# Half of the image patches copied on the chip instead of loaded, and the products that use them in two halves of pixels

## The chip, the core and the metric

The kernel runs on one core of a Trainium2 chip. A core has five instruction streams that run side by side and meet at semaphores: TensorE (PE, matrix products into PSUM), VectorE (DVE), ScalarE (ACT), GpSimd (POOL) and SyncE (SP, here a queue that issues DMAs). The metric is device microseconds of one execution, the median of several.

## What is computed

The input x has 2 images of 64 channels and 16x16 pixels. Three layers follow each other: an attention over sampled neighbours, an ordinary attention, and a routed feed-forward layer. The change lies in the first one, which is this, cut down:

```python
Q, K, V = Wq @ x, Wk @ x, Wv @ x                  # per image, 4 heads of 16 channels, 256 pixels
dirs = mean(x) @ dir_W.T + dir_b                  # per head 4 directions, then scaled to length 1
off  = dirs * linspace(-0.5, 0.5, 8)              # 4 x 8 = 32 sample points per pixel and head
sK, sV = bilinear(K, pixel + off), bilinear(V, pixel + off)
o    = softmax(Q . sK / 4) @ sV                   # 32 sampled keys per pixel
x    = Wo @ groupnorm(o) + bo + x
```

## The kernel before

The image is cut into 32 blocks of 2x4 pixels (`BI`, `BJ`), in 8 rows of 4 blocks (`NI`, `NJ`). Around each block lies a window of 10x12 = 120 pixels that holds all pixels a sample can touch. The host writes these overlapping windows out, 32 x 120 values per partition, and the kernel loads them as the tile `xw` in four DMAs of 480 KB (`windows_aps`), two from SP's queue and two from ACT's. The 128 partitions are 2 images of 64 channels.

No key is sampled. Instead PE multiplies each window of x with the folded query-key vectors of the block's own 8 pixels. These vectors are the tile `qk`: PE computes `wqk` from the weights (line 395), then four products of `wqk` with x, one per head and 256 pixels wide (line 402), and the four results are copied from PSUM into `qk` with each element 8 places from the next, image 0 by DVE (line 860), image 1 by ACT (line 716). `patches(u)` (line 415) are the products of windows and `qk` for one row of 4 blocks, 8 matmuls each (the trace shows each as two instructions). Their results are copied out by `g_copy` on ACT and DVE.

Beside this runs a chain for the sample weights, the taps: sum of x on DVE, a product with `dir_W` on PE (line 407), the directions and their squared length on DVE (lines 872 to 879), logarithm and exponential on ACT (729, 731), `unit` and two `offs` on DVE (885, 888), three ACT steps `dist_x`, `dist_y`, `hat_x` (736 to 742), and `nhat_y` and `taps` on DVE (896, 899). PE turns the taps (`turned_taps`, line 430) between `patches(4)` and `patches(5)`, and shifts them between the later ones (line 438). Then follow the sampled scores (line 467), the softmax and the averages.

Every engine works through its own instructions in the order in which they are written, so an instruction that waits holds up all behind it on that engine. `keep_busy(n, ...)` issues n products of zeros on PE (line 386).

Of the kernel before, what the change touches and what calls it, by code (L numbers as in the profile page):

```python
# [40 lines left out]
P = H * W  # L41
BH = B * HEADS
# [17 lines left out]
TOP = max(1, P // 2) - 1  # L60
CHUNKS = 4
SCALE = float(HD) ** -0.5
# [23 lines left out]

def program(nc, x_d, windows_d, turned_d, qk_d, mid_d, l0_d, l1_d, ffn_d, out_d):
    ctx = ExitStack()
    with ctx:
        def sb(name, shape, dt=F32):  # L90
            return ctx.enter_context(nc.sbuf_tensor(name, shape, dt))

        def sem(name):
            return ctx.enter_context(nc.semaphore(name))
# [133 lines left out]
        wqk_ps, dir_ps = bank[0], bank[5]  # L228
        QK_BANK = (1, 2, 3, 4)
        G_BANK = (5, 6, 1, 2, 3, 4, 5, 6)  # L230
        s_ps, prt_ps, tapst_ps = (bank[1], bank[2]), (bank[1], bank[2]), bank[0]
# [35 lines left out]
        def wait_windows(eng, bi):  # L267

            eng.wait_ge(windows_loaded[bi * CHUNKS // NI], 16)

# [9 lines left out]
        def qk_copy_aps(h, b):  # L280
            rows = slice(C * b, C * b + C)
            return qk[rows, :, b, h], bank[QK_BANK[h]][rows, 0:P]

# [13 lines left out]
        def prblk_aps(half, h):  # L297
# [3 lines left out]
                    prt_ps[half][rows, 0:P].rearrange("p (b s k) -> p b s k", b=B, k=BLOCKS))  # L301

        def windows_aps(c):
            at = slice(BLOCKS // CHUNKS * c, BLOCKS // CHUNKS * (c + 1))
            return (xw[:, at, :, :].rearrange("p n r w -> p (n r w)"),
                    windows_d[:, BLOCKS // CHUNKS * WIN * c:BLOCKS // CHUNKS * WIN * (c + 1)])

# [9 lines left out]
        def _(sync):  # L317
            sync.dma_start(packs["qk"][0:C, :], qk_d).then_inc(qk_loaded, 16)
            for c in (0, 2):
                sync.dma_start(*windows_aps(c)).then_inc(windows_loaded[c], 16)  # L320
            sync.dma_start(packs["l0"][:, :], l0_d).then_inc(l0_loaded, 16)
# [25 lines left out]
        def _(pool):  # L347
# [10 lines left out]
            pool.memset(prblk[:, :, :, :, :], 0.0).then_inc(pr_zeroed, 1)  # L358
            pool.memset(wv_heads[:, :, :, :, :], 0.0).then_inc(wv_zeroed, 1)
            pool.wait_ge(wv_zeroed, 1)  # L360
            pool.wait_ge(mid_loaded, 16)
            for h in range(HEADS):
                last = pool.tensor_copy(wv_heads[:, h, :, h, :], field("mid", "wv").rearrange("p (b h d) -> p b h d", b=B, h=HEADS)[:, :, h, :])
# [16 lines left out]
        def _(pe):  # L380
            mm = nc.tensor.matmul

            def keep_busy(products, free, width=512):

                for _ in range(products):
                    mm(free[:, 0:width], idle_bf[:, :].to_broadcast([128, 128]), idle_bf[:, :].to_broadcast([128, width]),  # L386
                       start=True, stop=True)
# [12 lines left out]
            pe.wait_ge(wqk_dve, 1)  # L400
            for h in range(HEADS):
                mm(bank[QK_BANK[h]][:, 0:P], wqk[:, h, :], x[:, :], start=True, stop=True).then_inc(qk_done, 1)  # L402
                if h == 0:

                    pe.wait_ge(mid_loaded, 16)
                    pe.wait_ge(xsum_ready, 1)
                    mm(dir_ps[:, 0:BH * STRIPS * 2], xsum[:, 0:1].to_broadcast([128, 128]), field("mid", "dir_w"), start=True,
                       stop=True).then_inc(dir_done, 1)

            def window(n):  # L410
                return xw[:, n, :, :].rearrange("p r w -> p (r w)")

            keep_busy(5, bank[0])

# [28 lines left out]
            pe.wait_ge(qk_dve, HEADS)  # L443
            pe.wait_ge(dirs_ready, 1)
            patches(0)
            patches(1)
            patches(2)
            patches(3)
            patches(4)
            turned_taps()  # L450
# [252 lines left out]
        def _(act):  # L703
            act.dma_start(x[:, :], x_d).then_inc(x_loaded, 16)
            act.preload_act_table_set("natural_log_exp_and_others")
            act.dma_start(packs["mid"][:, :], mid_d).then_inc(mid_loaded, 16)
            for c in (1, 3):
                act.dma_start(*windows_aps(c)).then_inc(windows_loaded[c], 16)
            act.wait_ge(wqk_zeroed, 1)
            act.wait_ge(wqk_done, 1)  # L710
            act.activation(*wqk_copy_aps(1), ACT.Copy, scale=SCALE).then_inc(wqk_act, 1)
            act.wait_ge(qk_zeroed, 1)

            def qk_copy(h):
                act.wait_ge(qk_done, h + 1)
                act.activation(*qk_copy_aps(h, 1), ACT.Copy).then_inc(qk_act, 1)  # L716

# [131 lines left out]
        def _(dve):  # L849
# [339 lines left out]
```

## Time and profile before

| what | value |
|---|---|
| median of 3 runs | 61.66 us (61.64, 61.66, 63.54) |
| the profiled execution's own time | 62.12 us |
| its span, first to last instruction | 60.3 us |
| busy share of the span | PE 85%, PE's weight loads 61%, DVE 57%, ACT 43%, POOL 12% |
| granted TensorE clock, mean | 1.00 of full speed |

The span leaves 62.12 - 60.3 = 1.82 us outside the first and last instruction. All times within the trace are counted from the span's start. PE's matmuls are pipelined, so that a busy PE need not be a PE at its peak.

### The profile page before, as it was taken

Reading aid. Unit: us, or ns where it says so; the run is one execution under the profiler, and the core shown is the slowest. Engines: PE = TensorE matmul, PEld = TensorE weight load, DVE = VectorE, ACT = ScalarE, POOL = GpSimd, SP = SyncE. Lnnn points to the kernel's source line nnn. Section 1 sums busy time; section 2 is a strip of 40 time slices with the busy share of each in tenths; the row PEclk is TensorE's granted clock in tenths of the full one; section 3 lists DMA queues with packets and bytes.
Section 4 is the critical chain, followed back from the end, with each engine's and each line's share of the span. In section 5 each row is a group of like instructions: output and inputs, shape, how many; then the busy total and the mean of one; then the engine's idle time right before and its main releaser. Section 6 shows DMA issues by size and latency. Waiting matters only on the chain.

```text
span 60.3 us, 1918 instructions
## 1 busy us (share of the span) xinstructions
PE 51.3 (85%) x811; PEld 36.7 (61%) x816; DVE 34.4 (57%) x103; ACT 26.2 (43%) x61; POOL 7.1 (12%) x22
## 2 busy tenths in 40 slices
PE   4999978999978398989997786999889999499930
PEld 1345828987844097989956263665548799064920
DVE  1904696763659958322246505519994026999760
ACT  2602895844250736572011244330038496089600
POOL 6897000000000000000000000000000000751000
DMA  0879993575342626502700000000000000000002
GB/s 0 241 201 362 392 416 142 172 201 163 139 137 58 208 96 182 155 11 41 281 16 0 0 0 0 5 5 0 0 0 11 0 0 11 0 0 0 0 4 83
DMA packets 2752, 5.63 MB, mean 93 GB/s; under 512 B 312, under 2 KB 888, under 8 KB 2744
## 3 DMA queue, kind: packets, MB, share of 16 engines
q1 hardware_dynamic: 2168, 4.27, 22.2%
q10 hardware_dynamic: 576, 1.25, 6.0%
q8 instruction: 6, 0.10, 0.6%
q14 instruction: 2, 0.02, 0.1%
HBM read 5.39 MB, written 0.13 MB: 91 GB/s over the span
## 4 chain that ended last, share of the span: by engine, by line
PE 63%; DVE 13%; ACT 12%; issue 5%; POOL 2%; DVEq 0%; POOLq 0%; ACTq 0%
PE psum L386 8%; PE psum L422 7%; PE psum L523 7%; PE psum L494 5%; ACT qk L716 4%; PE psum L608 4%; PE psum L585 4%; PE psum L438 4%; PE psum L619 3%; PE psum L643 2%; PE psum L535 2%; POOL xn2t L369 2%; PE psum L653 2%; PE psum L395 2%; PE psum L598 2%
## 5 line engine op out<-in xcount | busy, mean ns | idle before, releaser
L386 PE MATMUL psum<-idle_bf 128*128 128x512 bf16 (+1 forms) x33 | 10.6, 423 | 1.5 <-POOL idle_bf L348 0.9
L386 PEld LDWEIGHTS psum<-idle_bf 128*128 128x128 bf16 x38 | 3.6, 106 | 5.2 <-issue 2.3
L369 POOL TENSOR_SCALAR xn2t<-t,tmv,trstd 128x64 f32<-128x64 f32 x2 | 1.1, 585 | 45.8 <-ACT trstd L821 45.8
L1000 DVE TENSOR_REDUCE spread<-psum 128x2 f32<-128x512 f32 x8 | 4.9, 685 | 1.4 <-PE psum L585 1.4
L494 PE MATMUL psum<-prblk,taps_t 128*120 128x128 f32 x32 | 4.1, 278 | 1.2 <-ACT prblk L761 1.1
L422 PE MATMUL psum<-qk,xw 128*64 128x64 f32 (+1 forms) x128 | 4.6, 223 | 0.6 <-ACT qk L716 0.6
L814 ACT ACTIVATE pe<-psum 128x512 f32<-128x512 f32 x8 | 4.1, 603 | 2.0 <-PE psum L608 2.0
L422 PEld LDWEIGHTS psum<-qk,xw 128*64 128x64 f32 (+1 forms) x128 | 4.0, 134 | 1.5 <-ACT qk L716 1.1
L494 PEld LDWEIGHTS psum<-prblk,taps_t 128*120 128x120 f32 x32 | 3.7, 183 | 1.9 <-DVE prblk L937 1.9
L619 PEld LDWEIGHTS psum<-v,pe 128*64 128x64 f32 x128 | 3.9, 138 | 0.5 <-issue 0.3
L523 PE MATMUL psum<-wf,xwt 120*64 120x32 f32 x128 | 3.9, 223 | 0.2 <-issue 0.2
L619 PE MATMUL psum<-v,pe 128*64 128x17 f32 x128 | 4.1, 211 | 0.0
L523 PEld LDWEIGHTS psum<-wf,xwt 120*64 120x64 f32 x128 | 3.8, 138 | 0.3 <-issue 0.3
L941 DVE COPY wf<-psum 120x256 f32<-120x256 f32 x4 | 1.7, 425 | 1.9 <-PE psum L494 1.8
L716 ACT ACTIVATE qk<-psum 64x256 f32<-64x256 f32 x4 | 2.3, 636 | 1.0 <-PE psum L402 1.0
L608 PE MATMUL psum<-qm,kx 32*128 32x256 f32 x32 | 2.3, 400 | 0.3 <-ACT qm L810 0.3
L850 DVE MEMSET qk<- 128x2048 f32 x1 | 1.8, 1765 | 1.2 <-PEq L1182 1.2
L438 PE MATMUL psum<-eye,taps_t 128*120 128x128 f32 x14 | 2.4, 288 | 0.0
L962 DVE COPY ox<-psum 128x256 f32<-128x256 f32 x2 | 0.8, 425 | 2.7 <-PE psum L523 2.7
L765 ACT ACTIVATE wf<-psum 120x256 f32<-120x256 f32 x4 | 1.5, 385 | 1.9 <-PE psum L494 1.9
L724 ACT ACTIVATE taps<-psum 120x512 f32<-120x512 f32 x2 | 1.2, 597 | 2.6 <-PE psum L438 2.6
L585 PE MATMUL psum<-kx,qx 32*128 32x256 f32 x32 | 2.3, 399 | 0.0
(143 smaller groups left out, 91.0 us busy)
## 6 DMA issues: line engine op xcount, KB each, us to landing
xwt<-x_turned SPq DMA_DIRECT2D x8, 240.0 KB, 2.9
xw<-x_windows SPq DMA_DIRECT2D x2, 480.0 KB, 7.8
xw<-x_windows ACTq DMA_DIRECT2D x2, 480.0 KB, 7.8
pack_ffn<-pack_ffn_dram SPq DMA_DIRECT2D x1, 481.5 KB, 3.5
pack_l<-pack_l_dram SPq DMA_DIRECT2D x1, 322.0 KB, 9.1
pack_l<-pack_l_dram SPq DMA_DIRECT2D x1, 257.0 KB, 2.9
pack_mid<-pack_mid_dram ACTq DMA_DIRECT2D x1, 135.5 KB, 2.6
x<-x_dram ACTq DMA_DIRECT2D x1, 128.0 KB, 2.3
```

The costliest lines, as they stand in the source:

```text
L369: last = pool.tensor_scalar(xn2t[:, s, 0, :], t2[:, s, 0:C], tmv[:, 0, s, 0:1], trstd[:, 0, s:s + 1], ALU.subtract, ALU.mult)
L386: mm(free[:, 0:width], idle_bf[:, :].to_broadcast([128, 128]), idle_bf[:, :].to_broadcast([128, width]), start=True, stop=True)
L422: last = mm(bank[G_BANK[u]][part, PLACES * BH * m:PLACES * BH * (m + 1)], window(n)[:, part], qk[:, PLACES * n:PLACES * n + PLACES, :, :], ...
L438: last = pe.transpose(ps[0:WIN, P * n + 128 * b:P * n + 128 * b + 128], taps_t[:, b, PAD - SHIFT[s]:PAD - SHIFT[s] + WIN], eye[:, :])
L494: last = mm(bank[W_BANK[s]][0:WIN, 128 * b:128 * b + 128], taps_t[:, b, PAD - SHIFT[s]:PAD - SHIFT[s] + WIN], prblk[:, b, s, :, :], start= ...
L523: last = mm(bank[OX_BANK[u]][part, PLACES * HEADS * m:PLACES * HEADS * (m + 1)], xwt[:, n, part], wf[:, n, :, own], start=True, stop=True)
L585: last = mm(bank[S1_BANK[b][h]][:, P * s:P * s + P], qx[lane, b, 128 * s:128 * s + 128], kx[lane, b, :], start=True, stop=True)
L608: last = mm(bank[ST_BANK[b][h]][:, P * tc:P * tc + P], kx[lane, b, 128 * tc:128 * tc + 128], qm[lane, b, :], start=True, stop=True)
L619: last = mm(o1_ps[b][part, at:at + HD + 1], pe1[:, HEADS * b + h, tc, 128 * s + 64 * j:128 * s + 64 * j + 64], v1[:, tc, HEADS * b + h, :] ...
L716: act.activation(*qk_copy_aps(h, 1), ACT.Copy).then_inc(qk_act, 1)
L814: act.activation(pe1[:, HEADS * b + h, :, :].rearrange("p c t -> p (c t)"), bank[ST_BANK[b][h]][:, :], ACT.Exp, scale=SCALE).then_inc(pe1_ ...
L1000: dve.tensor_reduce(spread[:, b, :, h, HD], bank[S1_BANK[b][h]][:, :].rearrange("p (s t) -> p s t", s=2), AX.X, ALU.max).then_inc(max_read ...
```

## The change

The first 16 blocks (4 of the 8 block rows, `COPIED`) are no longer loaded as windows. The upper 16 rows of the padded image (`TOP_ROWS`, 24 columns wide, 192 KB) are loaded once as `xp`, as the second DMA of SP's queue. The four block rows are then cut out of `xp`, 480 elements per partition each: row 0 by DVE, row 1 by ACT, rows 2 and 3 by POOL. The lower half still comes as windows, in two DMAs of 480 KB. The products with `wqk` are done for 128 pixels at a time, into eight banks, and `qk` is filled in eight copies of 128 elements on each of DVE and ACT. `patches(0)` to `patches(3)` use the first half of the pixels, `patches(4)` and later ones the second. The five products of zeros ahead of the patches are gone, and POOL's four copies into `wv_heads` wait for the first patches. The patches' banks are numbered anew.

```diff
-CHUNKS = 4
+CHUNKS = 2
+COPIED = NI // 2
+TOP_ROWS = BI * (COPIED - 1) + WI
...
-        QK_BANK = (1, 2, 3, 4)
-        G_BANK = (5, 6, 1, 2, 3, 4, 5, 6)
+        QK_BANK = ((1, 2, 3, 4), (0, 7, 6, 5))
+        G_BANK = (1, 2, 3, 4, 5, 6, 1, 2)
...
+            if bi >= COPIED:
+                eng.wait_ge(windows_loaded[(bi - COPIED) * CHUNKS // (NI - COPIED)], 16)
+            else:
+                eng.wait_ge(*((xw_dve, 1), (xw_act, 1), (xw_pool, 1), (xw_pool, 2))[bi])
...
+        def xw_copy_aps(bi):
+            part, row, col = xp[:, BI * bi:BI * bi + WI, :].ap
+            rows = xp[:, BI * bi:BI * bi + WI, :]
+            return (xw[:, NJ * bi:NJ * bi + NJ, :, :].rearrange("p n r w -> p n (r w)"),
+                    bass.AP(rows.tensor, rows.offset, [part, [BJ, NJ], row, [1, WJ]]))
...
-            for c in (0, 2):
-                sync.dma_start(*windows_aps(c)).then_inc(windows_loaded[c], 16)
+            sync.dma_start(xp[:, :, :], xp_d).then_inc(xp_loaded, 16)
+            sync.dma_start(*windows_aps(0)).then_inc(windows_loaded[0], 16)
...
+            pool.wait_ge(xp_loaded, 16)
+            for bi in (2, 3):
+                pool.tensor_copy(*xw_copy_aps(bi)).then_inc(xw_pool, 1)
             pool.wait_ge(wv_zeroed, 1)
             pool.wait_ge(mid_loaded, 16)
+            pool.wait_ge(g_done, 1)
...
-            for h in range(HEADS):
-                mm(bank[QK_BANK[h]][:, 0:P], wqk[:, h, :], x[:, :], start=True, stop=True).then_inc(qk_done, 1)
...
+            for half in range(2):
+                for h in range(HEADS):
+                    if (half, h) == (1, HEADS - 1):
+                        pe.wait_ge(dirs_ready, 1)
+                    mm(bank[QK_BANK[half][h]][:, 0:HALF], wqk[:, h, :], x[:, HALF * half:HALF * half + HALF], start=True,
+                       stop=True).then_inc(qk_done, 1)
...
-            keep_busy(5, bank[0])
...
             pe.wait_ge(qk_act, HEADS)
             pe.wait_ge(qk_dve, HEADS)
-            pe.wait_ge(dirs_ready, 1)
             patches(0)
             patches(1)
             patches(2)
             patches(3)
+            pe.wait_ge(qk_act, 2 * HEADS)
+            pe.wait_ge(qk_dve, 2 * HEADS)
             patches(4)
...
             act.activation(*wqk_copy_aps(1), ACT.Copy, scale=SCALE).then_inc(wqk_act, 1)
+            act.wait_ge(xp_loaded, 16)
+            act.activation(*xw_copy_aps(1), ACT.Copy).then_inc(xw_act, 1)
...
-            qk_copy(0)
-            qk_copy(1)
+            for h in range(HEADS):
+                qk_copy(0, h)
...
-            qk_copy(2)
-            qk_copy(3)
+            for h in range(HEADS):
+                qk_copy(1, h)
```

On DVE, from the sum of x to the taps, the program stands like this before; `norm` and `dirs` also stand for the tiles `norm2` and `dirs2`.

```order
L857 TENSOR_REDUCE xsum<-x 128x1 [waits x_loaded]
L872 SCALAR_TENSOR_TENSOR dirs<-psum,pack_mid 128x64 [waits dir_done,mid_loaded]
L875 TENSOR_TENSOR dirs<-dirs 128x64 [waits dirs_ready]
L877 TENSOR_TENSOR norm<-dirs 128x32 [waits dirs2_ready]
L879 TENSOR_SCALAR norm<-norm 128x32 [waits norm_sum]
L860 COPY qk<-psum 64x256 [waits qk_done,qk_zeroed]
L860 COPY qk<-psum 64x256 [waits qk_done] x3
L885 TENSOR_TENSOR unit<-dirs,rnorm 128x64 [waits rnorm_ready]
L888 TENSOR_TENSOR offs<-unit,pack_mid 128x256 [waits unit_ready]
L888 TENSOR_TENSOR offs<-unit,pack_mid 128x256
L896 TENSOR_SCALAR nhat_y<-dist_y 128x256 [waits disty_ready]
L899 SCALAR_TENSOR_TENSOR taps<-nhat_y,hat_x 128x256 [waits hatx_ready,haty_ready]
```

With the change, the same stretch of DVE from behind the sum of x to the second half's copies:

```order
L893 COPY xw<-xp 128x480 [waits xp_loaded]
L882 COPY qk<-psum 64x128 [waits qk_done,qk_zeroed]
L898 SCALAR_TENSOR_TENSOR dirs<-psum,pack_mid 128x64 [waits dir_done,mid_loaded]
L901 TENSOR_TENSOR dirs<-dirs 128x64 [waits dirs_ready]
L903 TENSOR_TENSOR norm<-dirs 128x32 [waits dirs2_ready]
L905 TENSOR_SCALAR norm<-norm 128x32 [waits norm_sum]
L882 COPY qk<-psum 64x128 [waits qk_done] x3
L910 TENSOR_TENSOR unit<-dirs,rnorm 128x64 [waits rnorm_ready]
L913 TENSOR_TENSOR offs<-unit,pack_mid 128x256 [waits unit_ready]
L913 TENSOR_TENSOR offs<-unit,pack_mid 128x256
L882 COPY qk<-psum 64x128 [waits qk_done] x4
```

The copy out of `xp` and the first head's copy have moved ahead of `dirs`, the other three of the first half stand where all four stood, and the second half's four stand behind `offs` and ahead of `nhat_y`.

On PE, the products with `wqk` and the first matmul of the patches (`psum<-qk,xw`) stand like this before:

```order
L402 MATMUL psum<-x,wqk 128x256 [waits wqk_dve,wqk_act,x_loaded]
L407 MATMUL psum<-pack_mid,xsum 128x64 [waits xsum_ready,mid_loaded]
L402 MATMUL psum<-x,wqk 128x256 x3
L386 MATMUL psum<-idle_bf 128x512 x5
L422 MATMUL psum<-qk,xw 64x64 [waits dirs_ready,windows_loaded0,qk_dve,qk_act]
```

and like this with the change:

```order
L423 MATMUL psum<-x,wqk 128x128 [waits wqk_dve,wqk_act,x_loaded]
L429 MATMUL psum<-pack_mid,xsum 128x64 [waits xsum_ready,mid_loaded]
L423 MATMUL psum<-x,wqk 128x128 x6
L423 MATMUL psum<-x,wqk 128x128 [waits dirs_ready]
L442 MATMUL psum<-qk,xw 64x64 [waits xw_dve,qk_dve,qk_act]
```

There are eight products of half the width in place of four, the products of zeros are gone, the last product waits for `dirs_ready`, and the first patch waits for DVE's copy of the window (`xw_dve`) in place of a DMA.

On POOL, the end of the opening memsets and the copies into `wv_heads` stand like this before:

```order
L359 MEMSET wv_heads 128x512
L363 COPY wv_heads<-pack_mid 128x2x16 [waits mid_loaded,wv_zeroed]
L363 COPY wv_heads<-pack_mid 128x2x16 x3
```

and like this with the change:

```order
L373 MEMSET wv_heads 128x512
L376 COPY xw<-xp 128x480 [waits xp_loaded]
L376 COPY xw<-xp 128x480
L381 COPY wv_heads<-pack_mid 128x2x16 [waits g_done,mid_loaded,wv_zeroed]
L381 COPY wv_heads<-pack_mid 128x2x16 x3
```

The two copies out of `xp` come in between, and the `wv_heads` copies now wait for the first patches.

## Rows read from the trace of the kernel before

**Rows 1.** The page's first line.

```profile
span 60.3 us, 1918 instructions
```

**Rows 2.** Chain of waits, whole span: start us, us, what ran.

```profile
9.35 2.52 PE psum L422 x77
...
16.87 0.60 ACT taps L724
...
30.00 1.24 PE psum L535 x32
```

**Rows 3.** DVE timeline, 0 to 24 us: start, us, engine, line, tiles, count.

```profile
5.25 0.40 DVE L857 TENSOR_REDUCE xsum<-x 128x1 f32<-128x256 f32 x1
6.42 0.22 DVE L872 SCALAR_TENSOR_TENSOR dirs<-psum,pack_mid 128x64 f32<-128x64 f32 x1 [0.77 <-PE psum L407]
...
7.25 1.99 DVE L860 COPY qk<-psum 64x256 f32<-64x256 f32 x4
9.08 0.21 DVE L885 TENSOR_TENSOR unit<-dirs,rnorm 128x64 f32<-128x64 f32 x1
9.33 0.76 DVE L888 TENSOR_TENSOR offs<-unit,pack_mid 128x256 f32<-128x256 f32 x2
10.73 0.30 DVE L896 TENSOR_SCALAR nhat_y<-dist_y 128x256 f32<-128x256 f32 x1 [0.64 <-ACT dist_y L739]
11.20 0.43 DVE L899 SCALAR_TENSOR_TENSOR taps<-nhat_y,hat_x 128x256 f32<-128x256 f32 x1 [0.17 <-ACT hat_x L742]
11.55 1.08 DVE L864 COPY g<-psum 120x256 f32<-120x256 f32 x3
```

**Rows 4.** One DVE qk copy alone, timeline at 7.2 us.

```profile
7.25 0.61 DVE L860 COPY qk<-psum 64x256 f32<-64x256 f32 x1
```

**Rows 5.** One ACT qk copy alone, timeline at 8.0 us.

```profile
8.00 0.62 ACT L716 ACTIVATE qk<-psum 64x256 f32<-64x256 f32 x1
```

**Rows 6.** ACT timeline, 0 to 24 us; in brackets idle time before.

```profile
6.23 1.23 ACT L716 ACTIVATE qk<-psum 64x256 f32<-64x256 f32 x2 [0.96 <-PE psum L402]
...
8.00 1.08 ACT L716 ACTIVATE qk<-psum 64x256 f32<-64x256 f32 x2
9.79 0.51 ACT L736 ACTIVATE dist_x<-offs,pack_mid 128x256 f32<-128x256 f32 x1 [0.70 <-DVE offs L888]
...
10.61 0.49 ACT L742 ACTIVATE hat_x<-dist_x,pack_mid 128x256 f32<-128x256 f32 x1
```

**Rows 7.** PE timeline, 0 to 24 us.

```profile
6.14 1.51 PE L402 MATMUL psum<-x,wqk 128*128 128x256 f32 x6
7.49 1.25 PE L386 MATMUL psum<-idle_bf 128*128 128x512 bf16 x5
...
11.79 0.40 PE L430 MATMUL psum<-eye,taps 108*128 108x108 f32 x2
...
21.12 1.10 PE L494 MATMUL psum<-prblk,taps_t 128*120 128x128 f32 x8 [1.05 <-ACT prblk L761]
```

**Rows 8.** Windows of 1 us: busy by engine, then PEclk, DMA share, GB/s.

```profile
20.00:21.00 1.00, 0.07 (x1) 0.00 (x0) 0.90 (x4) 0.92 (x3) 0.00 (x0) 1.00 0.61 184
```

**Rows 9.** POOL timeline, the last memset of the start.

```profile
4.52 0.53 POOL L359 MEMSET wv_heads<- 128x512 f32 x1
```

**Rows 10.** POOL groups, whole span: shapes, count, busy us, mean ns.

```profile
L369 POOL TENSOR_SCALAR xn2t<-t,tmv,trstd 128x64 f32<-128x64 f32 x2 | 1.1, 585 | 45.8 <-ACT trstd L821 45.8
L376 POOL TENSOR_TENSOR res<-t,xn2t 128x128 f32<-128x128 f32 x2 | 1.0, 496 | 0.8 <-DVE xn2t L1030 0.6
L363 POOL COPY wv_heads<-pack_mid 128x32 f32<-128x32 f32 x4 | 0.7, 212 | 0.1
```

**Rows 11.** SP's DMA queue, timeline, 0 to 4 us.

```profile
1.35 1.04 SPq L320 DMA_DIRECT2D xw<-x_windows  x2
```

**Rows 12.** DMA issues of the page: KB each, us to landing.

```profile
xw<-x_windows SPq DMA_DIRECT2D x2, 480.0 KB, 7.8
...
pack_mid<-pack_mid_dram ACTq DMA_DIRECT2D x1, 135.5 KB, 2.6
```

More of the change, by code:

```diff
@@ L84, with program @@
 }
-def program(nc, x_d, windows_d, turned_d, qk_d, mid_d, l0_d, l1_d, ffn_d, out_d):
+def program(nc, x_d, xp_d, windows_d, turned_d, qk_d, mid_d, l0_d, l1_d, ffn_d, out_d):
     ctx = ExitStack()
@@ L100, in program @@
         x = sb("x", [128, P])
+        xp = sb("xp", [128, TOP_ROWS, WP])
         packs = {n: sb(f"pack_{n}", [128, PACKS[n][1]]) for n in PACKS}
@@ L185, in program @@
         x_loaded, qk_loaded, mid_loaded = sem("x_loaded"), sem("qk_loaded"), sem("mid_loaded")
+        xp_loaded, xw_pool, xw_act, xw_dve = sem("xp_loaded"), sem("xw_pool"), sem("xw_act"), sem("xw_dve")
         windows_loaded = [sem(f"windows_loaded{c}") for c in range(CHUNKS)]
@@ L267, in wait_windows @@
         def wait_windows(eng, bi):
-            eng.wait_ge(windows_loaded[bi * CHUNKS // NI], 16)
+            if bi >= COPIED:
+                eng.wait_ge(windows_loaded[(bi - COPIED) * CHUNKS // (NI - COPIED)], 16)
+            else:
+                eng.wait_ge(*((xw_dve, 1), (xw_act, 1), (xw_pool, 1), (xw_pool, 2))[bi])
         HALVES = [slice(64 * j, 64 * j + 64) for j in range(2)]
@@ L278, in wqk_copy_aps, with qk_copy_aps @@
             return wqk[rows, :, rows], wqk_ps[rows, 0:HEADS * C].rearrange("p (h c) -> p h c", h=HEADS)
-        def qk_copy_aps(h, b):
+        def qk_copy_aps(half, h, b):
             rows = slice(C * b, C * b + C)
-            return qk[rows, :, b, h], bank[QK_BANK[h]][rows, 0:P]
+            return qk[rows, HALF * half:HALF * half + HALF, b, h], bank[QK_BANK[half][h]][rows, 0:HALF]
         def g_copy_aps(u):
@@ L301, in prblk_aps @@
                     prt_ps[half][rows, 0:P].rearrange("p (b s k) -> p b s k", b=B, k=BLOCKS))
+        def xw_copy_aps(bi):
[3 more added lines that the diff above has]
+                    bass.AP(rows.tensor, rows.offset, [part, [BJ, NJ], row, [1, WJ]]))
         def windows_aps(c):
-            at = slice(BLOCKS // CHUNKS * c, BLOCKS // CHUNKS * (c + 1))
-            return (xw[:, at, :, :].rearrange("p n r w -> p (n r w)"),
-                    windows_d[:, BLOCKS // CHUNKS * WIN * c:BLOCKS // CHUNKS * WIN * (c + 1)])
+            blocks = (BLOCKS - NJ * COPIED) // CHUNKS
+            first = NJ * COPIED + blocks * c
+            return (xw[:, first:first + blocks, :, :].rearrange("p n r w -> p (n r w)"),
+                    windows_d[:, blocks * WIN * c:blocks * WIN * (c + 1)])
         def shifted_aps(i):
@@ L400, in _ @@
             pe.wait_ge(wqk_dve, 1)
-            for h in range(HEADS):
-                mm(bank[QK_BANK[h]][:, 0:P], wqk[:, h, :], x[:, :], start=True, stop=True).then_inc(qk_done, 1)
[L403 to L408, printed above, removed]
+            for half in range(2):
[4 more added lines that the diff above has]
+                       stop=True).then_inc(qk_done, 1)
+                    if (half, h) == (0, 0):
+                        pe.wait_ge(mid_loaded, 16)
+                        pe.wait_ge(xsum_ready, 1)
+                        mm(dir_ps[:, 0:BH * STRIPS * 2], xsum[:, 0:1].to_broadcast([128, 128]), field("mid", "dir_w"), start=True,
+                           stop=True).then_inc(dir_done, 1)
             def window(n):
                 return xw[:, n, :, :].rearrange("p r w -> p (r w)")
-            keep_busy(5, bank[0])
             def patches(u):
@@ L706, in _ @@
             act.dma_start(packs["mid"][:, :], mid_d).then_inc(mid_loaded, 16)
-            for c in (1, 3):
-                act.dma_start(*windows_aps(c)).then_inc(windows_loaded[c], 16)
+            act.dma_start(*windows_aps(1)).then_inc(windows_loaded[1], 16)
             act.wait_ge(wqk_zeroed, 1)
@@ L711, in _, with qk_copy @@
             act.activation(*wqk_copy_aps(1), ACT.Copy, scale=SCALE).then_inc(wqk_act, 1)
+            act.wait_ge(xp_loaded, 16)
+            act.activation(*xw_copy_aps(1), ACT.Copy).then_inc(xw_act, 1)
             act.wait_ge(qk_zeroed, 1)
-            def qk_copy(h):
-                act.wait_ge(qk_done, h + 1)
-                act.activation(*qk_copy_aps(h, 1), ACT.Copy).then_inc(qk_act, 1)
+            def qk_copy(half, h):
+                act.wait_ge(qk_done, HEADS * half + h + 1)
+                act.activation(*qk_copy_aps(half, h, 1), ACT.Copy).then_inc(qk_act, 1)
             def g_copy(u):
@@ L857, in _, with qk_copy @@
             dve.tensor_reduce(xsum[:, :], x[:, :], AX.X, ALU.add).then_inc(xsum_ready, 1)
-            def qk_copy(h):
-                dve.wait_ge(qk_done, h + 1)
-                dve.tensor_copy(*qk_copy_aps(h, 0)).then_inc(qk_dve, 1)
+            def qk_copy(half, h):
+                dve.wait_ge(qk_done, HEADS * half + h + 1)
+                dve.tensor_copy(*qk_copy_aps(half, h, 0)).then_inc(qk_dve, 1)
             def g_copy(u):
@@ L868, in shifted_copy @@
                 dve.tensor_copy(*shifted_aps(i)).then_inc(shifted_dve, 1)
+            dve.wait_ge(xp_loaded, 16)
+            dve.tensor_copy(*xw_copy_aps(0)).then_inc(xw_dve, 1)
+            dve.wait_ge(qk_zeroed, 1)
+            qk_copy(0, 0)
             dve.wait_ge(mid_loaded, 16)
@@ L879, in _ @@
             dve.tensor_scalar(norm2[:, :], norm2[:, :], 1e-12, None, ALU.max).then_inc(norm2_ready, 1)
-            dve.wait_ge(qk_zeroed, 1)
-            for h in range(HEADS):
-                qk_copy(h)
+            for h in range(1, HEADS):
+                qk_copy(0, h)
             dve.wait_ge(rnorm_ready, 1)
@@ L894, in _ @@
             offsets(1)
+            for h in range(HEADS):
+                qk_copy(1, h)
             dve.wait_ge(disty_ready, 1)
@@ L1161 @@
         "x_dram": block_order(a["x"]).reshape(128, P),
-        "x_windows": windows.reshape(128, BLOCKS * WIN),
+        "x_padded": np.ascontiguousarray(padded[:, 0:TOP_ROWS]),
+        "x_windows": np.ascontiguousarray(windows[:, NJ * COPIED:]).reshape(128, (BLOCKS - NJ * COPIED) * WIN),
         "x_turned": np.ascontiguousarray(windows.transpose(2, 1, 0)).reshape(WIN, BLOCKS * 128),
```

## The prediction

> **What bounds the kernel now.** I read the page's first line for the span, 60.3 us [rows 1], then the chain of waits to see where the end is set. The products of the patches take the chain at 9.35 us for 2.52 us, PE then works on without a gap until 16.87, where ACT's copy of the taps takes over, and the averages' outputs stand at 30.00 [rows 2]. So the place to look at is what lets PE start at 9.35, and what would stop it later. The timeline of DVE answers the first: its four qk copies run from 7.25 to 9.24 (7.25 + 1.99), and PE's first patch starts 0.11 after that [rows 2, 3]. The chain names ACT's copies, but those end at 9.08 (8.00 + 1.08) [rows 6]; DVE's are the later ones. The second stop is the taps: they are ready at 11.63 (11.20 + 0.43) [rows 3], and PE turns them at 11.79 [rows 7], just as the first five patches end (9.35 + 2.52 = 11.87). So before the change the patches and the taps meet almost exactly, and a change that brings only one of them forward gains nothing: **the gain is how much earlier the turned taps start.** Behind that point the order of work is the old one, so what is won there should reach the end, and PE's part up to 16.87 carries it.
>
> **What the change does to the first half of qk.** Four DVE copies of 256 elements start (1.99 - 0.61) / 3 = 0.46 us apart, one alone takes 0.61 [rows 3, 4]. No row shows one of 128. If all of the cost is per element, copies of 128 start 0.23 apart and take 0.31; if none is, 0.46 and 0.61. Between them helps the dense copy of as many elements (g, line 864): three take 1.08, so with about 0.42 for one they start 0.33 apart [rows 3]. Per element DVE pays (0.43 - 0.22) / (256 - 64) = 1.1 ns by the `taps` and `dirs` rows [rows 3], which leaves 0.05 of the 0.33 as fixed. If the extra 0.13 of the strided copy goes per element the half copy's pace is 0.25, if it is fixed 0.32. I take 0.29, with a duration of 0.44. DVE makes one of the first four ahead of `dirs` and three behind the norm, which still begin at 7.25 if `dirs` isn't late. They end at 7.25 + 2 x 0.29 + 0.44 = 8.27, and PE's first patch starts at 8.27 + 0.11 = 8.38, that is 0.97 earlier than 9.35.
>
> **Is `dirs` late?** Ahead of it DVE now has the copy out of `xp` and one half copy. DVE is free at 5.65 (5.25 + 0.40) and `dirs` starts at 6.42, with 0.77 idle [rows 3]. The half copy takes 0.29 of that, so 0.48 is left. For 480 elements the nearest SBUF-to-SBUF row is `nhat_y`, 0.30 for 256 [rows 3]: scaled whole it gives 0.56, with the 0.15 that a DVE instruction costs at no elements (0.22 - 64 x 1.1 ns) it gives 0.15 + 0.15 x 480 / 256 = 0.43. At the pace of the `taps` row, 0.43 for 256, it would be 0.81. I take 0.43, which fits the hole; the ends cost 0.08 and 0.33. ACT's copy has a hole of 0.96 ahead of 6.23 [rows 6]; at `dist_x`'s 0.51 for 256 [rows 6] it is at most 0.96 and still fits.
>
> **When the source is there.** `xp` takes the place of the first window DMA, issued at 1.35 [rows 11]. The neighbouring issues landed after 2.6 us for 135.5 KB and 7.8 for 480 KB [rows 12]; between them 192 KB gives 2.6 + 56.5 x 5.2 / 344.5 = 3.45, so 4.8 us (3.95 at the first, 9.15 at the last). POOL is free at 5.05 [rows 9], ACT at 5.27 (6.23 - 0.96) and DVE at 5.65, so 4.8 costs nothing. The lower half's windows are half the bytes and aren't wanted until `patches(4)`; SP's four turned loads and the pack behind them only come earlier, with the patches they wait for.
>
> **POOL's two copies.** A memset of 512 takes 0.53 [rows 9]; a two-input add of 128 takes 0.496, or 1.86 for 480 if scaled whole; the small copy's 0.212 for 32 would scale to 3.2 and the 0.585 for 64 of the scaled subtraction to 4.4 [rows 10]. The short rows are mostly fixed cost, so the value lies near the memset: I take 0.7 each. They end at 5.05 + 1.4 = 6.45. A patch row takes 2.52 / 5 = 0.50, so `patches(2)` and `patches(3)` want theirs at 9.39 and 9.89, and 3.4 us of cover remain. The `wv_heads` copies behind them, now held for the first patches, are wanted at 30.00 [rows 2], at no cost.
>
> **The taps and the second half.** `unit` started 0.16 before the fourth copy's end [rows 3], now at 8.11; ACT's reciprocal root is ready just before 8.00, as its next copy starts there [rows 6]. `offs` follow 0.25 later, at 8.36, and take 0.34 each (0.76 - 0.42). The second half's four copies start at 9.04 and end at 9.04 + 3 x 0.29 + 0.44 = 10.35. `nhat_y` follows at 10.19. ACT makes its own four from 8.00; full ones are 1.08 - 0.62 = 0.46 apart [rows 5, 6], half ones 0.23 to 0.46, I take 0.31, so `dist_x` starts at 9.24 in place of 9.79. `hat_x` starts 0.82 later [rows 6] at 10.06 and ends at 10.55. `taps` started 0.10 after its end [rows 3, 6], so at 10.65 in place of 11.20; ACT, not DVE, is the later one, since `nhat_y` is done at 10.49. The turned taps start at 11.79 - 0.55 = 11.24.
>
> PE's own side: `patches(0)` to `(3)` run from 8.38 to 10.40, `patches(4)` waits for DVE's 10.35 + 0.11 = 10.46 and ends at 10.96, ahead of the taps. The eight products of half the width are no hold-up: six instructions of 256 columns take 1.51 [rows 7], about 0.22 each, and 128-column ones (1.10 - 0.28) / 7 = 0.12 at the weights product [rows 7]; so the seven behind the `dirs` product end near 6.14 + 14 x 0.12 + 0.28 = 8.1, and the fourth at 7.1; the wait for `dirs_ready` ahead of the last is over at 6.64 (6.42 + 0.22). Taking away the five products of zeros, 1.25 us [rows 7], frees time in which PE would wait anyway.
>
> **Sum.** 0.55 us earlier at the turned taps, carried to the end: 62.12 - 0.55 = 61.57 for the profiled execution. The median of the runs is 0.46 below that execution, so the forecast is 61.66 - 0.55 = **61.1 us**. With the paces' ends: at 0.23 and 0.31 for all copies ACT's `dist_x` starts at 8.92 and the taps come 0.87 earlier, 60.8. At 0.46 and 0.61 DVE's second half starts at 9.56 and ends at 11.55; `nhat_y` at 11.39 with its 0.30 puts `taps` at 11.7, 0.5 later, 62.2. A measurement of this kernel tells about 2% (1.2 us) from no change, so even the best end counts as the same.
>
> **Rival 1: DVE's copy stands still until POOL's two are done.** Nothing in the trace shows a DVE copy between SBUF tiles beside a POOL instruction that reads SBUF, so it can't be excluded. Then DVE's copy starts at P, where POOL ends, and `dirs` at P + 0.33 + 0.29 in place of 6.42: late by P - 5.80. With 0.7 each P is 6.45 and the delay 0.65, so the sum is 0.10 on the slow side, 61.8 us. It decides from P = 6.35, that is 0.65 a copy; at 1.86 each P is 8.77 and the loss 2.4, 64.1. If DVE gets its turn between POOL's copies, it starts at 5.75 and loses nothing. The Trainium skill, page SBUF — State Buffer, section Who interferes with whom, states this as a rule: a DVE copy in a two-port mode and a GpSimd instruction hold one port pair by turns, and the second to start waits for the whole of the first. By that rule one of POOL's copies would surely hold DVE's up; the sum would be 61.1 by one and 61.8 by both; no row of before shows the two side by side. I give the rival 0.15.
>
> **Rival 2: halving buys nothing.** If a copy of 128 costs nearly what one of 256 does, eight cost DVE up to 1.84 us more, and the taps come no earlier or 0.5 later: 61.6 to 62.2. Against it speaks that 64 elements take 0.22 and 256 take 0.43 on the same engine [rows 3]. Chance 0.15.
>
> **Rival 3: a late source.** `xp` landing like a whole window (9.15) puts `dirs` at 9.77, 3.35 late, 64.5 us; POOL at 3.2 a copy ends at 11.45, `patches(3)` and `(4)` at 12.5, 0.7 later than 11.79, 62.4. Chance 0.06.
>
> **Rival 4: PE's clock falls** without the products of zeros. PE idles from 8.1 to 8.4 and a few tenths before the turned taps. Against it: it idled 1.05 us ahead of 21.12 [rows 7], in a window with the granted clock at 1.00, the 2.4 GHz level [rows 8]. At 1.2 GHz the patches would take 2.5 us longer, 63.6. Chance 0.04.
>
> **The numbers.** 0.60 is left for the forecast, between 60.8 and 61.5. 60.7 to 62.1 holds this, most of rivals 1 and 2, and little of the rest. Faster by over 2% (below 60.4) needs a gain beyond the bound of 0.87: 0.03. Slower by over 2% (above 62.9) is rivals 3 and 4 in part and the tail of rival 1: 0.09.
>
> **What would show it.** In the changed profile: the first patch near 8.4, and DVE's half copies 0.25 to 0.32 apart; DVE's `dirs` still at 6.4 (rival 1 puts it at 7 or later); POOL's copies done before 7; ACT's `dist_x` near 9.2; the turned taps near 11.2, with PE idle a little ahead of them; behind that, the same stretches as before, moved as a whole. The prediction is wrong if the turned taps move by something else than 0.55, or if a stage behind them takes the gain back.

## The result, and the profile with the change

The changed kernel took 63.36 us (median of 5 runs, 63.18 to 63.91); the kernel before, run beside it again, 62.73 us (5 runs, 61.64 to 63.54). The ratio is 1.021 with the interval 1.017 to 1.026: some 1.3 us slower, outside the range that was forecast (whether by more than 2% the interval leaves open). (Both kernels have executions that start slower than others; the ratios leave disturbed runs out.) The profiled execution took 63.91 us with a span of 62.1, against 62.12 and 60.3 [rows 1], so 1.8 us are to be found between the two traces.

The page's table of DMA issues, which answers [rows 12]: KB each and us from issue to landing.

```profile
xw<-x_windows ACTq DMA_DIRECT2D x1, 480.0 KB, 6.6
xw<-x_windows SPq DMA_DIRECT2D x1, 480.0 KB, 7.1
...
xp<-x_padded SPq DMA_DIRECT2D x1, 192.0 KB, 6.4
pack_mid<-pack_mid_dram ACTq DMA_DIRECT2D x1, 135.5 KB, 3.2
```

The small `xp` takes nearly as long as the windows of 480 KB beside it. The chain of waits now begins with it:

```profile
1.34 6.41 DMA xp<-x_padded
8.83 0.47 DVE norm L903
```

It lands at 1.34 + 6.41 = 7.75. DVE's timeline, answering [rows 3, 4] (start, us, engine, line, tiles; in brackets the idle time before and who ended it):

```profile
7.78 0.41 DVE L893 COPY xw<-xp 128x480 f32<-128x480 f32 x1 [2.08 <-DMA xp<-x_padded]
8.10 0.38 DVE L882 COPY qk<-psum 64x128 f32<-64x128 f32 x1
8.32 0.21 DVE L898 SCALAR_TENSOR_TENSOR dirs<-psum,pack_mid 128x64 f32<-128x64 f32 x1
8.57 0.23 DVE L901 TENSOR_TENSOR dirs<-dirs 128x64 f32<-128x64 f32 x1
8.83 0.45 DVE L903 TENSOR_TENSOR norm<-dirs 128x32 f32<-128x32 f32 x1
...
9.41 0.83 DVE L882 COPY qk<-psum 64x128 f32<-64x128 f32 x3
...
11.01 1.09 DVE L882 COPY qk<-psum 64x128 f32<-64x128 f32 x4
...
12.60 0.42 DVE L926 SCALAR_TENSOR_TENSOR taps<-nhat_y,hat_x 128x256 f32<-128x256 f32 x1 [0.17 <-ACT hat_x L764]
```

DVE stands 2.08 us with its copy out of `xp` in front, and `dirs` comes at 8.32 in place of 6.42. POOL's two copies, seen one by one, and ACT's, which answers [rows 6]:

```profile
7.81 0.82 POOL L376 COPY xw<-xp 128x480 f32<-128x480 f32 x1 [2.76 <-DMA xp<-x_padded]
8.57 0.67 POOL L376 COPY xw<-xp 128x480 f32<-128x480 f32 x1
```

```profile
7.78 0.60 ACT L733 ACTIVATE xw<-xp 128x480 f32<-128x480 f32 x1 [2.46 <-DMA xp<-x_padded]
```

POOL's second copy ends at 9.24, and DVE's sum into `norm`, 0.19 us long before, takes until 9.28. PE, answering [rows 7]:

```profile
4.77 1.46 PE L404 MATMUL psum<-idle_bf 128*128 128x512 bf16 x3
6.02 0.58 PE L423 MATMUL psum<-x,wqk 128*128 128x128 f32 x2
6.44 0.33 PE L429 MATMUL psum<-pack_mid,xsum 128*128 128x64 f32 x2
...
8.59 0.49 PE L423 MATMUL psum<-x,wqk 128*128 128x128 f32 x2 [0.42 <-DVE dirs L898]
10.34 2.52 PE L442 MATMUL psum<-qk,xw 128*64 128x64 f32 x80 [1.27 <-ACT qk L738]
13.17 0.38 PE L450 MATMUL psum<-eye,taps 108*128 108x108 f32 x2 [0.31 <-DVE taps L926]
```

The turned taps start 1.38 us later than before (13.17 against 11.79), and the averages' outputs keep 1.35 of it (31.35 against 30.00 in the chains, [rows 2]). A second loss lies far behind the change, at DVE's scaling of `wo_s` by the group norm's `grstd`. `grstd` ends at 33.32 + 0.20 in the kernel before, and DVE follows 0.10 us later:

```profile
33.62 0.29 DVE L983 TENSOR_SCALAR wo_s<-wo_gn,grstd 128x128 f32<-128x128 f32 x1
```

The changed kernel has 0.56:

```profile
35.39 0.29 DVE L1010 TENSOR_SCALAR wo_s<-wo_gn,grstd 128x128 f32<-128x128 f32 x1 [0.56 <-ACT grstd L812]
```

ACT is named, but its step starts at 34.67 and takes 0.20; DVE stands some 0.5 us beyond that, and the chain calls that piece "issue" (0.46 us at 34.93). From here to the last `fin` the distance is 1.77 us.

### The profile page after: what moved, and what is told of

Read it like the earlier page. It is cut to its first block, busy times and chain, and to the rows that moved or that the text cites. A ratio compares the mean times of both kernels' runs of the same rounds, so it can differ in the third digit from the quotient of the medians.

```text
span 62.1 us, 1940 instructions
## 1 busy us (share of the span) xinstructions
PE 51.8 (83%) x819; PEld 37.2 (60%) x819; DVE 35.0 (56%) x108; ACT 26.7 (43%) x66; POOL 8.5 (14%) x24
## 4 chain that ended last, share of the span: by engine, by line
PE 49%; DVE 15%; ACT 12%; DMA 10%; issue 5%; POOL 2%; SPq 1%; DVEq 0%; POOLq 0%
DMA xp<-x_padded 10%; PE psum L544 6%; PE psum L515 5%; PE psum L629 4%; PE psum L606 4%; PE psum L458 3%; PE psum L640 3%; PE psum L442 3%; PE psum L404 2%; PE psum L664 2%; PE psum L556 2%; POOL xn2t L387 2%; ACT qk L738 2%; PE psum L674 2%; PE psum L619 2%
## 5 line engine op out<-in xcount | busy, mean ns | idle before, releaser
L404 PE MATMUL psum<-idle_bf 128*128 128x512 bf16 (+1 forms) x33 | 11.1, 446 | 0.9 <-POOL idle_bf L362 0.9
L423 PE MATMUL psum<-x,wqk 128*128 128x128 f32 x16 | 2.6, 300 | 0.4 <-DVE dirs L898 0.4
L423 PEld LDWEIGHTS psum<-x,wqk 128*128 128x128 f32 x16 | 2.4, 209 | 1.0 <-DVE dirs L898 0.6
```

The costliest lines, as they stand in the source:

```text
L423: mm(bank[QK_BANK[half][h]][:, 0:HALF], wqk[:, h, :], x[:, HALF * half:HALF * half + HALF], start=True, stop=True).then_inc(qk_done, 1)
```

## The experiments

The first theory, A, is that `xp` is late because its packets share the 16 DMA engines with the windows issued around it, and that all behind it follows from DVE's order. Its rival is a transfer that is slow by itself, or a loss that sits in the halves. A third question is the 0.4 us at `wo_s`.

**The windows issued behind `xp`.** SP waits for `xp` to land, then issues both window DMAs and, behind them, the `l0` pack; ACT issues no windows.

```diff
             sync.dma_start(xp[:, :, :], xp_d).then_inc(xp_loaded, 16)
+            sync.wait_ge(xp_loaded, 16)
             sync.dma_start(*windows_aps(0)).then_inc(windows_loaded[0], 16)
+            sync.dma_start(*windows_aps(1)).then_inc(windows_loaded[1], 16)
...
-            act.dma_start(*windows_aps(1)).then_inc(windows_loaded[1], 16)
```

> The changed kernel, with both window DMAs and the l0 pack issued from SP only once xp has landed. Theory A (xp is late because its packets share the DMA engines with the windows issued around it): xp lands by 4.8 us in place of 7.75, dirs start at 6.4 to 6.7, the first patch near 8.3, the turned taps near 11.0 in place of 11.79 before the change; ratio to before 0.98 to 0.99. Theory B (xp is late for reasons of its own, such as its short rows or its place behind pack_qk): xp still lands after 6, ratio 1.01 or more. If POOL's copies now hold DVE's copy up, dirs come at 7.1 and the ratio is near 1.00.

62.12 us, ratio 0.999 (0.994 to 1.004). Its DMA issues, and then DVE:

```profile
xw<-x_windows SPq DMA_DIRECT2D x2, 480.0 KB, 4.0
...
xp<-x_padded SPq DMA_DIRECT2D x1, 192.0 KB, 3.1
```

```profile
5.62 0.39 DVE L894 COPY xw<-xp 128x480 f32<-128x480 f32 x1
6.42 0.38 DVE L883 COPY qk<-psum 64x128 f32<-64x128 f32 x1 [0.41 <-PE psum L425]
6.65 0.20 DVE L899 SCALAR_TENSOR_TENSOR dirs<-psum,pack_mid 128x64 f32<-128x64 f32 x1
```

Without the windows in its way `xp` takes 3.1 us, DVE's copy fits its hole, and the turned taps start at 11.33, 0.46 ahead of before. Theory A holds in that the loads issued around `xp` are what delays it, and a transfer slow by itself is refuted. The expected 0.98 to 0.99 did not come: PE's products of the averages (line 546) took 4.15 us in place of 3.93, and the wait at `wo_s` is there again, 0.44 us longer than before, so that `wo_s` starts at 33.78, 0.16 later than before.

**`xp` first on ACT's queue.** The issue is moved from SP to the head of ACT's.

```diff
-            sync.dma_start(xp[:, :, :], xp_d).then_inc(xp_loaded, 16)
...
+            act.dma_start(xp[:, :, :], xp_d).then_inc(xp_loaded, 16)
```

> The changed kernel, with xp issued first on ACT's queue, ahead of x and the middle pack, and the windows as in the change. Theory A: what is issued first meets no windows, so xp lands by 4 us, x by 4 and the middle pack by 5; dirs at 6.4 to 6.8, turned taps near 11.1, ratio 0.98 to 1.00. Theory B: xp lands after 6, ratio 1.01 or more.

64.94 us, ratio 1.035 (1.024 to 1.046). `xp` lands after 3.2 us, but what ACT issues behind it is late in its place:

```profile
xp<-x_padded ACTq DMA_DIRECT2D x1, 192.0 KB, 3.2
pack_mid<-pack_mid_dram ACTq DMA_DIRECT2D x1, 135.5 KB, 6.0
```

The product with `dir_W` waits 1.26 us for `pack_mid`, and `dirs` comes at 8.53. PE stands, and then this shows in the windows (stretch, cores, busy share of PE, PEld, DVE, ACT and POOL with their counts, PEclk, DMA share, GB/s):

```profile
6.00:7.00 1.00, 0.46 (x3) 0.27 (x2) 0.87 (x3) 0.82 (x2) 0.09 (x1) 1.00 0.97 344
7.00:8.00 1.00, 0.28 (x2) 0.28 (x2) 0.00 (x0) 0.00 (x0) 0.00 (x0) 0.84 0.66 265
8.00:9.00 1.00, 1.00 (x6) 1.00 (x7) 0.44 (x2) 0.02 (x1) 0.00 (x0) 0.50 0.28 110
```

After PE had worked 0.46 and 0.28 of two stretches, the granted clock is 0.50, the 1.2 GHz level, until about 11 us; the 14 products with `wqk` behind it take 3.16 us, against 1.78 in the run above. That this is the clock's doing is not shown: in a run below the same 14 took 3.30 us at a granted clock shown as 1.00. The turned taps come at 13.88.

**The halves alone.** All windows are loaded as before; nothing is copied on the chip. The rest of the change stays: no products of zeros ahead of the patches, the `wv_heads` copies held, the new bank numbers. The diff against the changed kernel, cut down to the copies:

```diff
-            act.wait_ge(xp_loaded, 16)
-            act.activation(*xw_copy_aps(1), ACT.Copy).then_inc(xw_act, 1)
...
-            dve.wait_ge(xp_loaded, 16)
-            dve.tensor_copy(*xw_copy_aps(0)).then_inc(xw_dve, 1)
```

> Only the products in two halves of pixels; all windows loaded as before the change, no xp and no copies. If the loss is all in the copies' source and the halves are worth what the changed trace shows (2.16 late at the norm, 1.38 late at the turned taps, so 0.78 won), the turned taps start near 11.0 and the ratio is 0.985 to 0.99. If halving costs as much as it wins, the ratio is 1.00 or more.

61.72 us, ratio 0.983 (0.976 to 0.990). PE:

```profile
8.48 2.05 PE L426 MATMUL psum<-qk,xw 128*64 128x64 f32 x64 [0.30 <-DVE qk L865]
10.71 0.66 PE L426 MATMUL psum<-qk,xw 128*64 128x64 f32 x16 [0.19 <-DMA xw<-x_windows]
11.41 0.38 PE L434 MATMUL psum<-eye,taps 108*128 108x108 f32 x2
```

The halves are a gain, and the loss is all the copies'. The windows as loaded before cost this kernel 0.19 us in one place (0.22 in its second profile), so the copies had almost nothing to save. Timed once more in more rounds:

> The halves alone (windows loaded as before), the same kernel as in the experiment with the halves alone, timed in more rounds. Theory: faster than before by the 0.4 to 0.8 us that the halves bring at the turned taps, ratio 0.985 to 0.995. Rival (the first ratio of 0.983 was the draw of few runs): 1.00 within 0.005.

61.73 us, ratio 0.986 (0.979 to 0.992), with the turned taps at 11.21. This version beats both kernels. Its profiles show only part of that: the span is 59.9 us in both, 0.4 less than before, while a ratio of 0.986 on 62.7 us is 0.9; where the other 0.5 lies was not traced.

**The copies alone.** The changed kernel with four products of 256 pixels, copies of 256 and the five products of zeros, as before.

```diff
-            for half in range(2):
-                for h in range(HEADS):
...
+            for h in range(HEADS):
+                mm(bank[QK_BANK[h]][:, 0:P], wqk[:, h, :], x[:, :], start=True, stop=True).then_inc(qk_done, 1)
```

> Only the copies out of xp; the products with wqk whole, as before the change. Theory A or B, with xp landing at 7 to 8: dirs near 8.1, the turned taps 1.9 to 2.2 us later than before, near 13.8, ratio 1.03 to 1.04. If instead the halves are what makes the changed kernel slow, the ratio is 1.00.

63.86 us, ratio 1.018 (1.011 to 1.025): slower, though less than expected. In the profiled execution `xp` landed after 5.3 us. DVE:

```profile
6.71 0.41 DVE L890 COPY xw<-xp 128x480 f32<-128x480 f32 x1 [1.23 <-DMA xp<-x_padded]
7.03 0.22 DVE L893 SCALAR_TENSOR_TENSOR dirs<-psum,pack_mid 128x64 f32<-128x64 f32 x1
7.28 0.35 DVE L896 TENSOR_TENSOR dirs<-dirs 128x64 f32<-128x64 f32 x1
7.67 0.45 DVE L898 TENSOR_TENSOR norm<-dirs 128x32 f32<-128x32 f32 x1
```

`dirs` is 0.61 late, and the squares of `dirs` and their sum take 0.13 and 0.26 longer than the 0.22 and 0.19 of before: 0.61 + 0.39 = 1.00, and the turned taps are 0.98 late (12.77).

**The copies moved behind.** As changed, but DVE's and ACT's copies out of `xp` stand behind the norm's steps instead of ahead of `dirs`.

```diff
-            dve.wait_ge(xp_loaded, 16)
-            dve.tensor_copy(*xw_copy_aps(0)).then_inc(xw_dve, 1)
             dve.wait_ge(qk_zeroed, 1)
             qk_copy(0, 0)
...
             for h in range(1, HEADS):
                 qk_copy(0, h)
+            dve.wait_ge(xp_loaded, 16)
+            dve.tensor_copy(*xw_copy_aps(0)).then_inc(xw_dve, 1)
```

> The changed kernel, same loads, with DVE's copy out of xp moved behind the first half's qk copies and ACT's behind its reciprocal root, so that dirs doesn't stand behind the wait for xp. If the loss is that wait's place in the queues: dirs at 6.4 to 6.8 in place of 8.32, turned taps at 11.5 to 11.9 (ACT's copy still sits ahead of its second half), ratio 0.995 to 1.01. If it is something else, the ratio stays at 1.02.

62.90 us, ratio 1.003 (0.998 to 1.008). `xp` landed after 5.0 us; DVE:

```profile
6.97 0.21 DVE L896 SCALAR_TENSOR_TENSOR dirs<-psum,pack_mid 128x64 f32<-128x64 f32 x1
7.21 0.36 DVE L899 TENSOR_TENSOR dirs<-dirs 128x64 f32<-128x64 f32 x1
...
8.61 0.39 DVE L907 COPY xw<-xp 128x480 f32<-128x480 f32 x1
```

Three zero products and the first product of `wqk` ran here as in the changed kernel's profile (4.77 for 1.46, then 6.02), yet `dirs` is at 6.97 and not 8.32. So of its 1.90 us there, 0.55 belong to that slower start and 1.35 to the wait for `xp`, with the copy behind it. The turned taps come at 12.19, 0.40 late and later than the expected 11.5 to 11.9; ACT's copy (8.45, 0.59 us) now stands ahead of its second half's copies. What the new place is worth by itself this run does not show, since `xp` also landed 1.41 us earlier than in the changed kernel's profile (6.34 against 7.75).

**Ten more instructions on DVE.** The kernel with the windows behind `xp`, and ten memsets of one element behind DVE's first memset. Theory C: the wait at `wo_s` depends on where DVE's instructions stand in its stream.

```diff
             dve.memset(qk[:, :, :, :], 0.0).then_inc(qk_zeroed, 1)
+            for n in range(10):
+                dve.memset(filler[:, n:n + 1], 0.0)
```

> Run e1 (windows issued once xp has landed) with ten one-element memsets more on DVE behind its first memset, where it idles; they change no result. In the changed kernel and in e1 DVE starts wo_s 0.5 us after ACT's grstd, where before the change it is 0.1. Theory C (this wait comes with a place in DVE's instruction stream, which five more instructions have brought to wo_s): with ten more it is gone from wo_s, which starts 0.1 after grstd, and the time is 0.4 below e1. Theory D (it comes from what ACT or DVE do there): wo_s stays 0.5 late, time as e1.

62.20 us, ratio 0.990 (0.983 to 0.997), an interval that overlaps the 0.994 to 1.004 without the memsets, so the expected 0.4 us is not shown in the time. There is no wait at `wo_s` (`grstd` starts at 32.25 and takes 0.20):

```profile
32.56 0.29 DVE L1014 TENSOR_SCALAR wo_s<-wo_gn,grstd 128x128 f32<-128x128 f32 x1
```

The same was done to the other two kernels. Five such memsets (as many as the change adds to DVE) in the kernel before:

> The kernel before with five one-element memsets on DVE behind its first memset, nothing else. Theory C (the wait of about 0.43 us ahead of the first wo_s comes from where DVE's instructions stand in its stream; the changed kernel has five more of them, and a count ten higher made it vanish): it now appears in the kernel before as well, wo_s starting about 0.5 after the grstd step's end (before: 0.1), and the time is 0.4 us longer, ratio 1.006 to 1.008, with everything ahead of it unchanged. Rival (the wait comes from what the changed kernel's transfers or copies do): no wait, ratio 1.00 within 0.004.

```profile
35.94 0.28 DVE L986 TENSOR_SCALAR wo_s<-wo_gn,grstd 128x128 f32<-128x128 f32 x1 [0.56 <-ACT grstd L791]
```

The wait is there, 0.56 as in the changed kernel, with nothing of the change in the program. In the time it doesn't show: ratio 1.000 (0.993 to 1.008), an interval that holds the expected 1.006 and none. (The profiled execution took 64.43 us, from slow products at its start; only this place is read from it.) Ten in the changed kernel:

> The changed kernel with the ten one-element memsets on DVE behind its first memset. Theory C: the wait at wo_s vanishes, so the loss at the end equals the loss at the turned taps; against the kernel before the ratio falls from 1.021 to about 1.015, with the turned taps late by 1.0 to 1.4 as far as xp lands 5.3 to 6.6 us after its issue. Rival: the wait stays, ratio 1.02.

```profile
34.38 0.29 DVE L1013 TENSOR_SCALAR wo_s<-wo_gn,grstd 128x128 f32<-128x128 f32 x1
```

The wait is gone. 63.17 us, ratio 1.001 (0.993 to 1.010), lower than expected; in the profiled execution `xp` landed after 5.3 us, `dirs` came at 7.24 and the turned taps at 12.08, 0.29 late. They follow the landing as in the changed kernel: 12.08 - 6.64 = 5.44 us behind it, against 13.17 - 7.75 = 5.42. PE's products of the averages took 4.41 us in place of 3.93 (4.15 with the windows behind `xp` and in the second profile of the halves), with 0.29 of "issue" ahead of 30.28, and `wo_s` starts 0.76 late; this was not followed up.

**The taps turned ahead of `patches(4)`.** The halves alone, with the turned taps put ahead of the second half's patches, and part of the second half's copies behind the taps.

```diff
+            turned_taps()
             pe.wait_ge(qk_act, 2 * HEADS)
             pe.wait_ge(qk_dve, 2 * HEADS)
             patches(4)
-            turned_taps()
```

> Run e3 (halves only) with the taps put ahead: half of the second half's copies moved behind hat_x on ACT and behind the taps on DVE, the taps turned ahead of patches(4), and the first shifts one step earlier. Turned taps at 10.9 to 11.1 in place of 11.41; if the patches behind them don't wait for the moved copies, the end comes 0.2 to 0.3 before e3, ratio 0.975 to 0.985; if they do, it is as e3.

63.02 us, but the runs (61.73 to 64.26) lie too far apart for a ratio. In the profiled one the 14 products with `wqk` took 3.30 us in place of 1.78, with the granted clock shown as 1.00, so it tells nothing of the order. Inconclusive.

**The changed kernel again.**

> The changed kernel once more, beside the others. Ratio 1.01 to 1.03; xp lands between 6.5 and 8 us and the turned taps follow it: 5.4 us after xp lands (13.17 - 7.75) if the queue behind xp is what sets them.

64.11 us, ratio 1.014 (1.005 to 1.024). `xp` landed after 6.6 us, `dirs` came at 8.47. In the profiled execution PE waited 1.45 us for `dirs` and 1.26 for `qk`, and then the windows show:

```profile
10.00:11.00 1.00, 0.52 (x15) 0.55 (x17) 0.97 (x5) 0.97 (x5) 0.00 (x0) 0.90 0.00 0
11.00:12.00 1.00, 1.00 (x24) 1.00 (x23) 1.00 (x5) 0.97 (x4) 0.52 (x4) 0.50 0.00 0
```

The first patches ran partly at the 1.2 GHz level, 4.07 us in place of 2.52 for 80 instructions, and the turned taps came at 14.48, some 6.6 us behind the landing in place of the expected 5.4.

## Why the prediction was wrong, step by step

**The step that failed is the landing of `xp`.** It was sized at 3.45 us, landing at 4.8, and so at no cost. It measured 6.4, landing at 7.75. The 3.45 was drawn by size between `pack_mid` and a window [rows 12]. As a transfer with nothing large in flight it was nearly right: 3.1 and 3.5 us in the two kernels with the windows held back. What it left out is what lies beside it: in five executions with the windows issued around it, it took 5.0 to 6.6 us. The Trainium skill, page DMA: Bandwidth & Descriptors, section Issuing engines are not separate DMA queues, says that DMAs of different issuing engines run on the same 16 DMA engines and interleave. The runs agree, though none shows the sharing of the engines itself: 3.1 against 6.4 us for the same 192 KB, and put first on the other queue it was fast at the cost of `pack_mid` (6.0 in place of 2.6). This is rival 3's mechanism, whose price was worked out with a landing at 9.15, and which had a chance of 0.06. By that rival's own working `dirs` starts 9.77 - 9.15 = 0.62 us behind the landing, which gives 8.37 for 7.75; it measured 8.32, so the path behind the landing was seen rightly that far. The stated bound of 9.15 held the landing, but that bound's cost was left out of the range.

**The place of the wait** passed the delay on. The prediction checked that the copy fits DVE's hole of 0.77 us; the hole was there, but at 5.65, and the copy came at 7.78. All behind it on DVE waited too: `dirs`, the norm, and with ACT's root the patches and the taps. Moved behind the norm, the same copies left 0.40 us of the 1.38, but with `xp` landed at 6.34; how much of that the new place gained is not shown.

**The halves** gained more than forecast. From `dirs` at +1.90 and the norm's +0.26, the turned taps should be 2.16 late; they are 1.38 late, so the halves gave 0.78 us (forecast 0.55). With the halves alone it is 0.68 and 0.69: `dirs` 0.30 and 0.11 late by the slower start, the turned taps 0.38 and 0.58 early. DVE's copies of 128 start 0.21 to 0.24 apart (the estimate was 0.29), the end of the bounds at which all of the cost is per element, while one alone takes 0.37 to 0.40 (0.44), not the 0.31 of that end. ACT's start 0.19 to 0.25 apart (0.31). Rival 2 is refuted.

**Rival 1** did not come as it was priced. In the changed kernel its condition, POOL's copies under way ahead of DVE's, never arose: both engines started with the landing, at 7.81 and 7.78. DVE's copy was not held: 0.41 us, as estimated (0.43). POOL was: a copy takes 0.58 and 0.59 in the kernels with `xp` first on ACT's queue and with the copies moved behind, and 0.82 and 0.67 here, with DVE's copy and then its squares of `dirs` beside them. So the estimate of 0.7 came near partly by luck. The condition did arise in the kernel with the windows behind `xp` and ten memsets, where POOL started first:

```profile
5.30 0.54 DVE L897 COPY xw<-xp 128x480 f32<-128x480 f32 x1
```

```profile
4.99 0.58 POOL L379 COPY xw<-xp 128x480 f32<-128x480 f32 x1
5.51 0.77 POOL L379 COPY xw<-xp 128x480 f32<-128x480 f32 x1
```

DVE's copy took 0.15 us longer than the 0.39 of the kernel without the memsets, and it ended at 5.84, while POOL's second ran to 6.28. So it was held, but it did not stand still until POOL's two were done.

What was also held on DVE is what the prediction didn't name: the sum into `norm`, 0.45 in place of 0.19, ending 0.04 after POOL's second copy. The step with `pack_mid` and PSUM as sources, `dirs`, was not held (0.21). The Trainium skill, page SBUF — State Buffer, section Who interferes with whom, says that a DVE instruction with two SBUF inputs contends with a GpSimd instruction that reads SBUF. The trace agrees in three kernels (0.45; 0.35 and 0.45; 0.36), each ending 0.04 to 0.08 after a POOL copy.

**Rival 4**, the fall of PE's clock, does not come with the missing products of zeros alone. In the first profile PE stood 0.42 and 1.27 us and was busy for 0.58 and 0.08 of the stretches from 8 to 9 and 9 to 10 us, and the granted clock is 1.00 throughout. In the second execution and in that with `xp` on ACT's queue it fell to 0.50 after PE had waited for `dirs` and `qk`, or for `pack_mid`. A mean granted clock of about 0.97 over the execution stands on record for 8 of the 25 executions of the kernels with the copies ahead of `dirs` (the changed one in both timings, the copies alone, the ten memsets), but also for 3 of the 49 of the kernel before that ran beside the experiments. That a late source brings it about is thus not shown.

**"Behind that point the order of work is the old one"** held to the averages' outputs, and then 0.42 us were lost at `wo_s`, to which nothing in the forecast pointed.

**The sum as measured**, at the end of the trace: 1.35 (the wait for `xp` and its copy ahead of `dirs`) + 0.26 (norm held by POOL) - 0.78 (halves) + 0.42 (`wo_s`) = 1.25 us. The ratio of 1.021 on 62.7 us is 1.3. That the two meet so closely is partly luck: the first term hangs on the landing, which took 5.0 to 6.6 us with the same loads, and the second timing of the changed kernel gave 1.014, or 0.9 us. The profiled pair shows 1.77, as the first product with `wqk` also started 0.55 later (6.02 against 5.47), behind three zero products of 1.46 us in place of 0.82. That is no part of the change: it came and went between executions of several kernels (0.82 to 1.46), the changed one's second profile having 0.82.

## What to carry to other kernels

Ask of a DMA not how large it is but what else is in flight between its issue and its landing: here a small transfer issued among large ones took 5.0 to 6.6 us in place of 3.1, and moving it ahead of another made that one late. An instruction that waits for a DMA holds up all behind it on its engine, 1.35 us here, so it is best put behind what doesn't need it (what the move gains by itself was not shown); a hole that is long enough is not enough when the data comes after the hole. And before a load is replaced, look whether its late arrival ends any wait at all: here only 0.19 and 0.22 us did, in the two profiles of the halves, while the other half of the edit, alone, is the faster kernel.

## What the runs showed of the hardware

- A wait of about 0.5 us on DVE, called "issue", moves with the number of instructions ahead of it in DVE's stream. At the first `wo_s` it is absent in the kernel before and with one instruction more (the copies alone), there with five more, be they the change's or memsets, and gone with ten more again; with four more (the halves alone) 0.18 us of it stands ahead of the second `wo_s`, the next instruction. What causes it is open.
- Three zero products of 512 columns took 0.82 us in some executions and 1.46 in others at a granted clock shown as 1.00 in both. The same holds of the 14 products with `wqk` behind them, 1.78 and 3.30 us. So a granted clock shown as 1.00 does not say that the products run at their usual pace; what sets it is open.
- In the kernel with ten memsets and the windows behind `xp`, the granted clock also fell to 0.50, from 52 to 55 us, long after the change. Eight products there took 1.04 us in place of 0.66, and the 1.06 us by which that profile was ahead until then was gone at 56.3 us.
